# Last four token tiles of a fused attention + MoE kernel: own x buffers, one run of projections, joint norm scales, shared weights in another order

### What does this kernel compute?

```python
# per core: x is [2048, 1024]
h = layernorm(x)
q, k, v = split(h @ Wqkv.T)             # 16 heads of 64
# attention inside 8 chunks of 256 tokens; scores * lam (by position), softmax
x = x + attn(q, k, v) @ Wout.T + bout
h = layernorm(x)
w = softmax(h @ gate_w.T), kept for the top 2 of 8 experts
out = sum_e w[e] * (silu(h @ G[e].T) * (h @ U[e].T)) @ D[e].T      # 1408 wide
out += sigmoid(h @ sg.T) * ((silu(h @ SG.T) * (h @ SU.T)) @ SD.T)  # shared, 2816 wide
return x + out
```

### Which lines change?

Tiles 12 to 15 get residual buffers of their own (XD, in scratch that attention has left by then) and statistics of their own (ST3); their x is loaded in steps 27 and 33. Their projections run one after another ahead of the shared expert. A new item "lr" makes the four scales and shifts together, and each tile's norm is then a single pass. Weight piece PB is issued in quarters in steps 32 to 35; PC moves from step 34 to behind LB; LA is issued at chunk 1 instead of 3, LB at 7 instead of 5, LC at 11 instead of 7. Routing steps "soft" and "top2" move four chunks back. VectorE waits at chunk 12 until the new buffers are free.

```diff
--- before.py
+++ after.py
@@ -154,6 +154,20 @@
     KR = [bfv(B_SCR + S_QK + i * 1024 + 512, 512) for i in range(3)]
     SQ = [bfv(B_SCR + S_SQ + i * 512, 512) for i in range(4)]
     XNT2 = [bfv(B_XNT2 + i * 4096, 4096) for i in range(4)]
+
+
+    XD = [f32v(B_SCR + o, 1024) for o in (S_XNT, S_XNT + 2048, S_XNT + 4096, S_SQ)]
+    ST3 = nc.alloc_sbuf_tensor("stc", [128, 72], F32)
+
+    def xr_of(t):
+        return XR[t % 4] if t < 12 else XD[t - 12]
+
+    def st2_of(t):
+        return ST2[t % 2] if t < 12 else ST3[:, (t - 12) * 18:(t - 11) * 18]
+
+    def sem_xr(t):
+        return ("sXR%d" % (t % 4), 16 * (t // 4 + 1)) if t < 12 else ("sXD%d" % (t - 12), 16)
+
     WS = bfv(0, B_XNT2)
     HI = B_HI
     LO = B_LO
@@ -403,20 +417,21 @@
         SCHED.append(("step", g))
     for kind, lo, hi in (("lx", 0, NT), ("ln", 0, NT), ("ls", 0, NT)):
         assert [it[1] for it in SCHED if it[0] == kind] == list(range(lo, hi)), kind
-    late = {}
-    for i in range(8):
-        late[i] = [("l2n", 11 + i), ("fx", 10 + i, 0), ("fx", 10 + i, 1), ("g", 9 + i)]
-        late[i] = [it for it in late[i] if 0 <= it[1] < NT and it not in SCHED]
+    SCHED += [("o", 12, 0), ("o", 12, 1), ("l2", 12), ("l2n", 11), ("g", 10),
+              ("o", 13, 0), ("o", 13, 1), ("l2", 13), ("o", 14, 0), ("o", 14, 1), ("l2", 14),
+              ("fx", 11, 0), ("fx", 11, 1), ("o", 15, 0), ("o", 15, 1), ("l2", 15), ("lr",)]
+    late = {0: [("l2n", 12), ("g", 11)], 1: [("l2n", 13), ("fx", 12, 0)], 2: [("fx", 12, 1)],
+            3: [("l2n", 14), ("fx", 13, 0), ("g", 12)], 4: [("fx", 13, 1)],
+            5: [("l2n", 15), ("fx", 14, 0), ("g", 13)], 6: [("fx", 14, 1)],
+            7: [("fx", 15, 0), ("g", 14)], 8: [("fx", 15, 1)], 9: [("g", 15)]}
     for tg in range(4):
         for i in range(22):
-            if tg == 0 and i < 4:
-                SCHED += [("o", 12 + i, 0), ("o", 12 + i, 1), ("l2", 12 + i)]
             SCHED.append(("sc", tg, i))
             if i == 1 and tg:
                 SCHED.append(("sd", tg - 1))
             if tg == 0:
                 SCHED += late.get(i, [])
-            for at, item in (((0, 8), "soft"), ((0, 12), "top2"), ((1, 4), "ranks"),
+            for at, item in (((0, 12), "soft"), ((0, 16), "top2"), ((1, 4), "ranks"),
                              ((1, 6), "places"), ((1, 10), "steps")):
                 if (tg, i) == at:
                     SCHED.append((item,))
@@ -467,7 +482,7 @@
 
...
@@ -489,6 +504,14 @@
                     eng.wait_ge(S["ln1"], t - 2)
                 eng.dma_start(XL[(t - 4) % 3], d_x[t * 128:(t + 1) * 128, :]
                               ).then_inc(S["sXL%d" % ((t - 4) % 3)], 16)
+
+            def load_xd(t):
+                eng.wait_ge(S["kmm"], 24 if t < 14 else 32)
+                eng.wait_ge(S["vmm"], 24 if t < 14 else 32)
+                if t == 15:
+                    eng.wait_ge(S["bmm"], 2 * NG)
+                eng.dma_start(XD[t - 12], d_x[t * 128:(t + 1) * 128, :]
+                              ).then_inc(S["sXD%d" % (t - 12)], 16)
 
             def load_xr(t):
                 if t >= 4:
@@ -517,12 +540,17 @@
                     for t in range(4):
                         load_xr(t)
                     eng.dma_start(d_out[T:T + 128, :], d_zero[:]).then_inc(S["sZ"], 16)
-                elif it[0] == "l2n" and it[1] + 4 < NT:
+                elif it[0] == "l2n" and it[1] + 4 < 12:
                     load_xr(it[1] + 4)
+                elif it[0] == "step" and it[1] in (27, 33):
+                    for t in (12, 13) if it[1] == 27 else (14, 15):
+                        load_xd(t)
 
             eng.wait_ge(S["sg"], 1)
             eng.wait_ge(S["att"], NG)
             eng.wait_ge(S["lxe"], NT)
+            eng.wait_ge(S["ln2"], NT)
+            eng.wait_ge(S["sS23"], 64)
             eng.dma_start(CST, d_cst[:]).then_inc(S["sCN"], 16)
             eng.dma_start(ROWSI, d_rows[:]).then_inc(S["sCN"], 16)
         @block.gpsimd
@@ -585,8 +613,9 @@
                 ).then_inc(S["sG%d" % (b % 6)], 16)
 
             def add_bout(t):
-                eng.wait_ge(S["sXR%d" % (t % 4)], 16 * (t // 4 + 1))
-                eng.tensor_tensor(XR[t % 4], XR[t % 4], BOUT, ALU.add
+                nm, val = sem_xr(t)
+                eng.wait_ge(S[nm], val)
+                eng.tensor_tensor(xr_of(t), xr_of(t), BOUT, ALU.add
                                   ).then_inc(S["xrb"], 1)
 
             conv = 0
@@ -613,12 +642,10 @@
                         eng.wait_ge(S["ln1"], NT)
                         eng.wait_ge(S["lx"], NT)
                         load_w(HI, d_shw[0:128, :], 0, P1, "sPA")
-                    if g == 32:
+                    if g >= 32:
+
                         eng.wait_ge(S["kmm"], NG)
-                        load_w(HI, d_shw[0:128, :], P1, P2, "sPB")
-                    if g == 34:
-                        eng.wait_ge(S["av"], 64)
-                        load_w(HI, d_shw[0:128, :], P2, ROW, "sPC")
+                        load_w(HI, d_shw[0:128, :], *cols(P1, P2)[g - 32], "sPB")
                 elif it[0] == "o" and it[2] == 1 and 4 <= it[1] + 2 < NT:
                     add_bout(it[1] + 2)
                 elif it[0] == "l2n":
@@ -639,17 +666,21 @@
                 elif it[0] == "sc":
                     tg, i = it[1:]
                     c = i_c(tg, i)
-                    if c == 3:
+                    if c == 1:
 
 
                         eng.wait_ge(S["omm"], 32)
                         load_w(LO, d_shw[128:256, :], 0, P1, "sLA")
-                    if c == 5:
+                    if c == 7:
                         eng.wait_ge(S["ln2"], NT)
                         for k in range(4):
                             eng.wait_ge(S["sS2%d" % k], 64)
                         load_w(LO, d_shw[128:256, :], P1, P2, "sLB")
-                    if c == 7:
+                    if c == 9:
+
+                        eng.wait_ge(S["av"], 64)
+                        load_w(HI, d_shw[0:128, :], P2, ROW, "sPC")
+                    if c == 11:
                         eng.wait_ge(S["ge"], NT)
                         eng.wait_ge(S["xc"], NT)
                         eng.wait_ge(S["sXN0"], 128)
@@ -1178,9 +1210,26 @@
                         eng.wait_ge(S["sXN%d" % (t_ % 2)], 16 * (t_ // 2))
                     else:
                         eng.wait_ge(S["l2"], 1)
-                    eng.dma_start(d_out[t_ * 128:(t_ + 1) * 128, :], XR[t_ % 4]
+                    eng.dma_start(d_out[t_ * 128:(t_ + 1) * 128, :], xr_of(t_)
                                   ).then_inc(S["sS2%d" % (t_ % 4)], 16)
-                    norm(XN2[t_ % 2], XR[t_ % 4], ST2[t_ % 2]).then_inc(S["ln2"], 1)
+                    if t_ < 12:
+                        norm(XN2[t_ % 2], xr_of(t_), st2_of(t_)).then_inc(S["ln2"], 1)
+                    else:
+                        st = st2_of(t_)
+                        act(XN2[t_ % 2], xr_of(t_), AF.Identity, bias=st[:, 17:18],
+                            scale=st[:, 16:17]).then_inc(S["ln2"], 1)
+                elif k_ == "lr":
+
+                    eng.wait_ge(S["l2s"], NT)
+                    st = ST3[:].rearrange("p (t c) -> p t c", c=18)
+                    act(st[:, :, 16], st[:, :, 15], AF.Ln)
+                    eng.drain()
+                    act(st[:, :, 16], st[:, :, 16], AF.Exp, scale=-0.5)
+                    eng.drain()
+                    for t in range(4):
+                        act(st[:, t, 17:18], st[:, t, 14:15], AF.Identity,
+                            scale=st[:, t, 16:17])
+                    eng.drain()
                 elif k_ == "fx":
                     t_, hf = it[1], it[2]
                     eng.wait_ge(S["fx"], 2 * t_ + hf + 1)
@@ -1520,14 +1569,14 @@
                     t_, hf = it[1], it[2]
                     eng.wait_ge(S["omm"], 2 * t_ + hf + 1)
                     eng.wait_ge(S["xrb"], t_ + 1)
-                    x = XR[t_ % 4][:, hf * 512:(hf + 1) * 512]
+                    x = xr_of(t_)[:, hf * 512:(hf + 1) * 512]
                     tt_(x, o_bank(it)[:], x, ALU.add).then_inc(S["x2"], 1)
                 elif k_ == "l2":
                     t_ = it[1]
-                    if t_ >= 2:
+                    if 2 <= t_ < 12:
                         eng.wait_ge(S["ln2"], t_ - 1)
                     eng.drain()
-                    norm_stats(XR[t_ % 4], ST2[t_ % 2]).then_inc(S["l2s"], 1)
+                    norm_stats(xr_of(t_), st2_of(t_)).then_inc(S["l2s"], 1)
                 elif k_ == "soft":
                     eng.wait_ge(S["ge"], NT)
                     eng.wait_ge(S["sCN"], 32)
@@ -1550,6 +1599,11 @@
                     eng.wait_ge(S["ssil"], c + 1)
                     if c >= 24:
                         eng.wait_ge(S["sd"], 8 * ((c - 24) // 22 + 1))
+                    elif c == 12:
+
+                        eng.wait_ge(S["ln2"], NT)
+                        for k in range(4):
+                            eng.wait_ge(S["sS2%d" % k], 64)
```

### What did one profiled run look like?

How to read it: one execution, slowest core, us unless ns; L and a number is a source line. 1 busy time by engine, 2 the same in 40 slices (tenths; PEclk the granted TensorE clock), 3 DMA queues, 4 the chain that set the end, 5 groups by cost and what they waited for, 6 DMA issues and landing times.

```text
span 1599.4 us, 24763 instructions; the slowest of 8 cores (1564.4 to 1599.4 us)
## 1 busy us (share of the span) xinstructions
PE 1455.5 (91%) x8183; PEld 726.2 (45%) x8183; DVE 518.2 (32%) x1114; ACT 415.6 (26%) x826; POOL 420.5 (26%) x441
## 2 busy tenths in 40 slices
PE   4999999988689999999999958999999699979995
PEld 1544555544444444444444424454455355535543
DVE  3577665553113132152121112222222122212222
ACT  4477665663331011011011011111111111111110
POOL 3143344442210110110110313333333233333321
PEclk9999999987789999999999979999999899989998
DMA  9855556859689589489439956498639844983752
GB/s 192 150 134 125 118 102 120 161 116 198 129 136 121 75 98 110 69 97 109 68 58 166 168 106 100 75 232 229 110 48 290 224 53 94 277 203 59 200 91 40
DMA packets 49690, 209.91 MB, mean 131 GB/s; under 512 B 18368, under 2 KB 18624, under 8 KB 43392
## 3 DMA queue, kind: packets, MB, share of 16 engines
q0 software_dynamic: 41744, 181.91, 63.6%
q1 hardware_dynamic: 5520, 18.02, 4.0%
q10 hardware_dynamic: 2304, 8.39, 1.3%
HBM read 611.08 MB, written 76.81 MB: 430 GB/s over the span
## 4 chain that ended last, share of the span: by engine, by line
PE 77%; DMA 15%; issue 3%; POOL 2%; DVE 1%; ACT 1%; ACTq 0%; DVEq 0%; POOLq 0%; SPq 0%
PE pb L746 73%; DMA big<-wb,big 11%; DMA big<-wv 2%; DMA xnd<-big 1%; PE pb L1041 1%; PE pb L1000 1%; DMA out<-big 1%; PE pb L1032 1%; DMA big<-x 1%; POOL out L702 1%; ACT big L1190 0%; PE pb L973 0%; DVE big L1237 0%; PE pb L843 0%; DVE mxb L1484 0%
## 5 line engine op out<-in xcount | busy, mean ns | idle before, releaser
L746 PE MATMUL pb<-big 128*128 128x512 bf16 (+3 forms) x6666 | 1348.5, 361 | 69.0 <-DMA big<-wb,big 58.8
L746 PEld LDWEIGHTS pb<-big 128*128 128x128 bf16 (+1 forms) x6666 | 602.7, 99 | 740.5 <-issue 141.0
L1237 DVE TENSOR_TENSOR big<-big,pb 128x512 bf16<-128x512 bf16 (+1 forms) x207 | 136.1, 658 | 616.4 <-PE pb L746 386.7
L1102 ACT ACTIVATE big<-pb 128x512 bf16<-128x512 f32 (+1 forms) x237 | 137.4, 580 | 694.6 <-PE pb L746 660.1
L1240 DVE TENSOR_SCALAR big<-pb,big 128x512 f32<-128x512 f32 x110 | 82.6, 751 | 256.7 <-PE pb L746 250.1
L1102 ACT ACTIVATE big<-pb,negb,lcols 128x256 bf16<-128x256 f32 x256 | 123.3, 566 | 48.0 <-PE pb L746 47.7
L1216 ACT COPY big<-pb 128x1024 bf16<-128x1024 bf16 x39 | 39.5, 1012 | 291.4 <-PE pb L1032 287.8
L570 POOL TENSOR_TENSOR big<-big 128x512 bf16<-128x512 bf16 x64 | 66.4, 1038 | 171.7 <-DVE big L1476 87.1
L688 POOL DMA_INDIRECT big<-wb,big x74 | 74.9, 1013 | 122.8 <-issue 83.5
L688 POOL DMA_INDIRECT big<-ffnw,big x37 | 36.6, 989 | 244.4 <-PE pb L746 238.2
L702 POOL DMA_INDIRECT out<-big x39 | 62.6, 1604 | 84.4 <-DMA out<-big 48.3
(11 more groups left out here) (87 smaller groups left out, 591.1 us busy)
## 6 DMA issues: line engine op xcount, KB each, us to landing
wb<-ffnw POOLq DMA_DIRECT2D x24, 896.0 KB, 24.4
big<-x SPq DMA_DIRECT2D x32, 512.0 KB, 8.7
wb<-ffnw POOLq DMA_DIRECT2D x12, 1024.0 KB, 26.0
out<-big ACTq DMA_DIRECT2D x16, 512.0 KB, 3.3
big<-shw POOLq DMA_DIRECT2D x8, 896.0 KB, 19.2
big<-edw POOLq DMA_DIRECT2D x8, 896.0 KB
xnd<-big POOLq DMA_DIRECT2D x16, 256.0 KB, 6.0
big<-shw POOLq DMA_DIRECT2D x4, 1024.0 KB, 17.5
```

Source lines behind the costliest of these rows:

```text
L746: return eng.matmul(out, lhsT, rhs, start=start, stop=stop, skip_group_check=True)
L1102: return eng.activation(out, in_, func, bias=bias, scale=scale)
L1237: return eng.tensor_tensor(out, a, b, op)
```

### How fast was the old version?

| | before |
|---|---|
| time, median of 3 | 1599.44 us (1594.95 to 1601.72) |
| profiled execution | 1600.97 us, span of its slowest core 1599.4 us |
| spans of the eight cores | 1564.4 to 1599.4 us |
| TensorE busy | 1455.5 us (91%) |
| VectorE / ScalarE / GpSimd busy | 518.2 / 415.6 / 420.5 us |
| DMA packets | 209.91 MB, mean 131 GB/s |
| chain that ended last | PE 77%, DMA 15%, issue 3% |

### What was expected?

It took 360 to 480 us as latency-bound, TensorE waiting for the last four tiles' norms: 48 us lost, less 3 and 6, gives 39 saved, less 2 or 3 in the expert stage: 1563 us, range 1549 to 1583.

### Did it help?

Run time went down by 2.3%.

The changed kernel takes 1564.35 us (median of five executions; 1599.44 before). One of the five took 1736.38 us, with half of its cores at a granted clock of about 0.85; without it, the ratio to the kernel before is 0.9771, with a 95% interval of 0.9749 to 0.9794. The prediction was 1563 us. The profiled execution, at 1559.13 us the fastest of them, has spans of 1522.3 to 1557.5 us over the eight cores, against 1564.4 to 1599.4; the mean span went from 1580.6 to 1541.1 us.

What follows compares the result with a forecast made beforehand.

Steps and rivals of the forecast that it cites:

- The bound: Around 360 to 480 us: latency, TensorE waiting for the last four tiles' norms; about 48 us lost, 26 idle, 22 to clock.
- the terms of the sum: At 360 to 480 us: 48 lost, less 3 for joint scales and 6 for weights, gives 39 us saved.
- What was said to hold the norms: Tiles 12 to 15: residual store (13.65 us), next x load (10.50), bias add (2.28), normalised-row store (20.06), table loads; first two removed.
- The weights ahead of the stores: First half's down weights stand ahead of the normalised-row stores (20.06 us, saturated queue); moving them shortens these, size not given.
- 0 to 10 us: Before the first down projection: TensorE's wait for the last gate/up and both down pieces; 6 us taken in the sum.
- 9.4 MB: Last gate/up and both down pieces, behind the norms: landing takes 40 to 59 us at 160 to 240 GB/s.
- The joint scales: Norms of tiles 12 to 15: one pair of tables paid for instead of four, about 1.3 us per load.
- 3 us aside: At the joint scales of tiles 12 to 15: one or two waits remain, 2 to 4 us, 3 in the sum.
- a table load each for Ln and Exp: In each late tile's norm before the change: Ln and Exp each need a table load, about 1.3 us each.
- Projections in one go: Ahead of the shared chunks: the eight projection halves run back to back and shared chunks cover the norms; no separate size.
- The strongest way to the other side: Shared weights and conversions pile up, TensorE falls to half clock, expert weights come late: about 1610 us; slower 0.02.
- the expert stage: After the shared expert: waits for weights, 58.8 us in all, take back 2 or 3 us of the gain.

### Why was the prediction right in its number and wrong in its reason?

**The main cause.** Before, one chunk of the shared expert was followed by a norm, two transpose halves and the gate of a tile. ScalarE copies the first half out of PSUM only after the next tile's norm, which stands ahead of it in its queue, and the second half needs that bank. TensorE lost 20.2 us in such waits in 345 to 480 us (mean of eight cores) and then ran at half clock: 16 gate matmuls took 3.56 us where they take 1.92 us at full clock. The change puts the two halves of a tile behind different chunks of 3.6 us and the norms mostly two chunks apart. A run tested this spreading by itself, with x loaded late, the old weight order, each tile's own scales and the projections between the chunks, as before. From the change it kept the tiles' own buffers, the later routing steps and the later last weight piece; another run with these, and with projections ahead in place of the spreading, gained next to nothing (0.9956). With the spreading, the waits in front of transposes fell to 0.2 us, but those in front of gates rose from 6.3 to 15.5, so idle time fell by 11.0 us, from 30.4 to 19.4, and the clock rose from 0.798 to 0.866. The moment of the first add of a shared result into the output came 21.4 us earlier (516.1 us instead of 537.5, mean of eight cores) and the ratio was 0.9893. The whole change brought that moment 34.3 us forward, and the ratio to 0.9771. Spreading is thus the largest part, not the whole.

**The bound was read rightly.** The forecast said that 360 to 480 us is bound by latency and that about 48 us are lost there, 26 idle and 22 to a lowered clock. The change took idle time in 345 to 480 us from 30.4 to 10.8 us and the clock from 0.798 to 0.935. Counted as the forecast did, busy time by clock, the loss there went from about 52 to 19 us, so 33 came back. The forecast took nearly all of the loss as recoverable, 39 us; the first shared add came 34.3 us earlier (29.9 on core 1, from which the rows were read). At the end it forecast 36 us and 35.1 were measured. That the two agree so closely is in part luck, as the terms of the sum below are off in both directions.

**What was said to hold the norms did not.** The forecast read the chain of waits: a residual tile's store (13.65 us), the load of the next x (10.50), the bias add (2.28). It took the removal of the first two as the core of the gain. With x of tiles 12 to 15 loaded late again, in the otherwise changed kernel, the ratio was 0.9777 against 0.9771; with early x and own buffers alone in the kernel before it was 0.9964, about 6 us. Those 26 us, from 358.6 to 385.3, lay over work: in 360 to 380 us TensorE was busy 18.97 of 20 us, and 18.98 in the changed kernel. The chain follows one dependence back, and a long transfer in it says nothing of how long TensorE stood idle meanwhile; the list of waits, with 19.8 us in front of the transposes, did.

**The weights ahead of the stores mattered little.** The forecast gave them part of a 20.06 us store. With the old weight order in the changed kernel the ratio was 0.9789, not told apart from 0.9771, and the first shared add came 2.8 us later. The new order of the weights also costs something. In the changed kernel TensorE waits for shared weights on core 1 for 2.9 us at about 491 us, and the 43 matmuls behind it took 11.06 us, where 48 take 10, so some 5 us in all. One more core waited 2.6 us, six not at all. The forecast allowed 0 to 10 us and took 6, right for core 1. It expected 9.4 MB in 40 to 59 us; they took 64 (429.3 to 493.5 us), as all queues together moved 152 GB/s there and not 160 to 240.

**The joint scales were right in kind.** Without them the changed kernel has a ratio of 0.9828 and the first shared add comes 7.4 us later, so they give 7 to 9 us. The forecast set 3 us aside for waiting for them; none came, as TensorE was busy 10.00 of the 10 us from 390 to 400, around and behind their making. The forecast counted a table load each for Ln and Exp. The timeline shows one load of 1.28 us for both, and the second is Silu's, on the way back to a chunk; in 345 to 480 us the loads fell from 13 to 3. The Trainium skill, in "ScalarE: Activation LUTs", section "Table sets: the hidden batching unit", says that one set holds both Ln and Exp, so that Exp behind Ln needs no load; this trace agrees. Its section "What ACT_TABLE_LOAD costs" gives about 1283 ns for the load alone, which is this trace's mean.

**Projections in one go** did nearly nothing by themselves: run ahead of the chunks alone, with dense norms, they left 17.8 of the 20.2 us of transpose waits and gave a ratio of 0.9956 with an interval that reaches 1.0001. What they buy is that all four statistics exist before the first chunk, which the joint scales need. What this order would give without joint scales but with the spreading was measured too: 0.9877 and a first add at 515.4 us, beside 0.9893 and 516.1 with the spreading alone.

**Two cures for one wait.** If the norms stay dense in the changed kernel, with scales made jointly, transpose waits are 5.5 us, the loss is 9.4 us at the first shared add and the ratio is 0.9806. If they stay dense with own scales, late x and the old weight order, the waits are 17.8 us and nearly all is lost (0.9956). A copy behind a norm hurts by that norm's length: shorten the norm, or move the copy, and part of the wait goes either way. That it is the joint scales among the three that shorten it is argued from the timeline, where the table load and the three small steps are gone; joint scales in the kernel before, alone, were not run.

**The strongest way to the other side**, weights and conversions arriving late (1610 us), did not come: the wait for shared weights was 2.9 us. The forecast took 2 to 3 us off for the expert stage. In the profiled executions 5.2 us were gained there instead (mean spans fell by 39.5 us), with waits for expert weights in 860 to 1610 us going from 42.4 to 39.0 us. That is no proof of a gain: the changed kernel's profiled execution was its fastest, mean spans of the kernel before differ by 12 us between executions on one chip (1576.1 to 1587.9), and in the median time the whole gain is 35.1 us. What the expert stage gave or took is open.

### What carries over to other kernels?

Where engines walk one common order, look in each engine's queue for a short step that another engine waits for (here a copy of 0.56 us) behind a long one that nobody waits for yet (a norm with a table load and a wait for a store), and put work of the waiting engine between the two. Rank causes by the list of waits of the busy engine, not by the longest pieces of the chain. Count waits in front of every consumer, as a wait that disappears in one place can come back in another: here half of it went from the transposes to the gates. Test parts both ways, taken out of the change and put alone into the old kernel: here that showed that the part with the longest transfers beside it was worth 0 to 9 us of 35. The weight order and the joint scales were only taken out.

### What did the runs show of the hardware?

Here a drop of the clock cost about as much again as the wait before it. In the kernel before, after a wait of 5.99 us, the window 410 to 420 us has a granted clock of 0.50, the 1.2 GHz level. In the changed kernel one wait of 3.74 us at 414 to 418 us is enough: the gates behind it take 2.55 us instead of 1.92, the next chunk's 16 matmuls 6.33 us instead of 3.61, together 3.4 us beside the wait, and the clock of the window 420 to 430 us is 0.71. Not every wait has such a price: with the norms spread alone, gates behind a wait of 2.76 us took 1.92 us.

```profile
417.87 2.55 PE L778 MATMUL pb<-gwsb,big 128*128 128x9 f32 x16 [3.74 <-ACT big L1239]
...
420.27 6.33 PE L778 MATMUL pb<-big 128*128 128x512 bf16 x16
```

The Trainium skill, in "TensorE: Matmul & The Clock Gate", section "What's actually happening", gives these two levels, 1.2 GHz idle and 2.4 GHz busy; the trace agrees. In the changed kernel the wait itself came from a store of normalised rows that took 19.12 us behind two weight pieces, and is what the change leaves in this stretch:

```profile
396.24 19.12 DMA xnd<-big
```
